# The products with the values: one burst of matmuls per two query tiles, in place of two parts in two steps

## The edit

Both parts of the products for two query tiles are issued in the step in which the first part stood (9, 13, 1, 5). The matmuls, their operands and their order among themselves stay the same; so do the waits ahead of the first part and the signal behind the last matmul.

```diff
-LAG_PV = (6, 7)
+LAG_PV = 6
...
-            def values(n, parity, two, part):
+            def values(n, parity, two):
...
-                if part == 0:
-                    pe.wait_ge(t_taken, n * GROUPS + groups_before(4 * two + 4))
-                    if two == 0:
-                        pe.wait_ge(act_took, n * FILLS + FILLS)
-                    if two % 2 == 0:
-                        at_least(pe, o_taken, n * 2 + two // 2)
-                    blocks = blocks[:two + 1]
-                else:
-                    blocks = blocks[two + 1:]
+                pe.wait_ge(t_taken, n * GROUPS + groups_before(4 * two + 4))
+                if two == 0:
+                    pe.wait_ge(act_took, n * FILLS + FILLS)
+                if two % 2 == 0:
+                    at_least(pe, o_taken, n * 2 + two // 2)
...
-                if part == 1:
-                    ins.then_inc(pv_done, 1)
+                ins.then_inc(pv_done, 1)
...
-                    for part in range(2):
-                        late = lagging(n, s, LAG_PV[part], cur, prev)
-                        if late and late[1] % 4 == 3:
-                            values(late[0], parity ^ late[2], late[1] // 4, part)
+                    late = lagging(n, s, LAG_PV, cur, prev)
+                    if late and late[1] % 4 == 3:
+                        values(late[0], parity ^ late[2], late[1] // 4)
```

## The program it belongs to

```python
s = jnp.einsum('bhid,bhjd->bhij', q * scale, k)
gm = jax.lax.stop_gradient(jnp.max(s, axis=-1, keepdims=True))   # over the whole row
p = jnp.where(causal_mask, 0.0, jnp.exp(s - gm))
num = jnp.einsum('bhij,bhjd->bhid', p, v)
out = num / (jnp.sum(p, axis=-1, keepdims=True) + EPS)
...
return out @ Wo + bo
```

## Baseline

| what | value |
| --- | --- |
| time, median of 3 runs (range) | 1492.64 us (1492.4 to 1494.19) |
| span of the profiled execution | 1489.1 us |
| the profiled execution's busy PE | 1433.6 us, 96% |
| busy DVE | 1140.6 us, 77% |
| busy ACT | 996.2 us, 67% |
| busy POOL | 661.8 us, 44% |
| products with the values (L997), 2688 records | 305.4 us, mean 358 ns |
| scores (L958 and L960), 2048 records | 845.4 us |
| chain that ended last | PE 85%, DVE 8%, ACT 2% |

### Its profile

The page is one execution under the profiler, slowest core; times in us unless marked ns, Lnnn a source line. Parts: engine busy times, 40 slices in busy tenths (PEclk is TensorE's granted clock), DMA queues, the critical chain, the costliest instruction groups (busy, mean ns, idle before and its releaser), DMA issues.

```text
span 1489.1 us, 31901 instructions
## 1 busy us (share of the span) xinstructions
PE 1433.6 (96%) x9308; PEld 1095.8 (74%) x9308; DVE 1140.6 (77%) x3289; ACT 996.2 (67%) x2630; POOL 661.8 (44%) x1107
## 2 busy tenths in 40 slices
PE   4899999999999999999999999999999999979998
PEld 3677777777777777777777777777777777758777
DVE  6877777777777777777777777777777777868886
ACT  3677767777777777776777777777777676663333
POOL 3444444444445544444444444554444444432222
PEclk8999999999999999999999999999999999998999
DMA  7444433343344444443334334444444333300000
GB/s 191 105 106 105 101 86 86 86 104 81 84 99 104 104 104 104 104 104 87 86 84 103 84 84 97 104 104 104 104 104 104 89 86 67 69 1 8 15 15 22
DMA packets 61877, 129.37 MB, mean 87 GB/s; under 512 B 11088, under 2 KB 33296, under 8 KB 61840
## 3 DMA queue, kind: packets, MB, share of 16 engines
q1 hardware_dynamic: 57616, 126.82, 36.1%
q10 hardware_dynamic: 4224, 2.10, 0.5%
HBM read 9.87 MB, written 2.10 MB: 8 GB/s over the span
## 4 chain that ended last, share of the span: by engine, by line
PE 85%; DVE 8%; issue 2%; ACT 2%; DMA 1%; SPq 1%; POOL 1%; ACTq 0%; DVEq 0%; POOLq 0%
PE o_ps L997 19%; PE s_ps L958 17%; PE t_ps L971 16%; PE s_ps L960 15%; PE m_ps L1010 4%; PE m_ps L929 4%; DVE neg_max L702 3%; PE m_ps L936 2%; PE m_ps L938 1%; PE m_ps L937 1%; PE t_ps L1128 1%; PE t_ps L1118 1%; DVE probsT L750 1%; ACT probs L517 1%; DVE stats L657 1%
## 5 line engine op out<-in xcount | busy, mean ns | idle before, releaser
L702 DVE TENSOR_REDUCE neg_max<-s_ps 128x1 f32<-128x1024 f32 x512 | 625.4, 1221 | 296.9 <-PE s_ps L960 289.3
L423 POOL TENSOR_TENSOR probs<-probs,rden 128x128 f32<-128x128 f32 x512 | 206.2, 403 | 681.7 <-DVE rden L724 681.7
L532 ACT COPY probsT<-t_ps 128x512 f32<-128x512 f32 (+3 forms) x768 | 345.8, 487 | 196.4 <-PE t_ps L971 194.1
L958 PE MATMUL s_ps<-kh_stack,q_stack 128*128 128x512 f32 x1024 | 441.3, 431 | 12.4 <-ACT probs L519 8.9
L960 PE MATMUL s_ps<-kl_stack,q_stack 128*128 128x512 f32 x1024 | 404.1, 395 | 0.0
L517 ACT ACTIVATE probs<-s_ps,neg_max 128x128 f32<-128x128 f32 (+6 forms) x448 | 312.6, 698 | 121.8 <-DVE neg_max L702 119.3
L971 PE MATMUL t_ps<-ident,probs 128*128 128x128 f32 x2304 | 334.7, 272 | 1.3 <-ACT probsT L532 1.3
L971 PEld LDWEIGHTS t_ps<-ident,probs 128*128 128x128 f32 x2304 | 281.0, 141 | 65.0 <-issue 1.4
L426 POOL TENSOR_SCALAR probs<-probs,rden 128x128 f32<-128x128 f32 (+6 forms) x448 | 311.7, 696 | 0.0
L997 PE MATMUL o_ps<-probsT,v 128*64 128x256 f32 (+1 forms) x2688 | 305.4, 358 | 0.8 <-ACT probsT L532 0.8
L958 PEld LDWEIGHTS s_ps<-kh_stack,q_stack 128*128 128x128 f32 x1024 | 193.3, 189 | 93.8 <-ACT probs L519 30.5
(11 more groups left out here) (129 smaller groups left out, 1381.8 us busy)
## 6 DMA issues: line engine op xcount, KB each, us to landing
kh_stack<-k_high SPq DMA_DIRECT2D x128, 256.0 KB, 4.4
kl_stack<-k_low SPq DMA_DIRECT2D x128, 256.0 KB, 5.6
q_stack<-q_high SPq DMA_DIRECT2D x64, 256.0 KB, 3.5
q_stack<-q_low SPq DMA_DIRECT2D x64, 256.0 KB, 4.9
xcur<-xT SPq DMA_DIRECT2D x31, 512.0 KB, 3.1
wcur<-in_L_attn_Wkv SPq DMA_DIRECT2D x64, 64.0 KB, 3.0
stream<-in_L_attn_x SPq DMA_DIRECT2D x4, 512.0 KB, 5.9
wcur<-in_L_attn_Wq SPq DMA_DIRECT2D x32, 64.0 KB, 3.7
```

The lines of the kernel that those rows point to most:

```text
L423: ins = nc.gpsimd.tensor_tensor(pr[:, 0:P], pr[:, 0:P], rden[:, s:s + 1].to_broadcast([P, P]), ALU.mult)
L532: nc.scalar.copy(buf[:, j0:j0 + k, tile_cols(t % 2)], t_ps[g % 2][:, 0:k * P].rearrange("p (j q) -> p j q", q=P))\
L702: nc.vector.tensor_reduce(neg_max[:, s:s + 1], s_ps[s % 2][:], AX.X, ALU.max, negate=True).then_inc(max_ready, 1)
L958: nc.tensor.matmul(s_ps[s % 2][:, half(c)], qs, kh_stack[parity][:, h, half(c)], start=True, stop=False)
```

## Forecast, written ahead of the run

PE was taken to bound the attention; new idle time of 2.7 us, less the old 0.22 and the gain of 1.1, made 1.4 us a pair, 44 us over 32: 1537 us, range 1505 to 1565.

## Timing with the edit

Run time went up by 2.6%.

The changed kernel takes 1532.64 us (median of 4 runs, 1532.07 to 1535.39) against 1493.41 us of the kernel before in the same comparison: a ratio of 1.0263, 95% interval 1.0248 to 1.0277. It is 39.2 us slower.

What follows compares the result with a forecast made beforehand.

Steps and rivals of the forecast that it cites:

- What bounds the kernel: In the attention, PE bounds the kernel: within a pair of 40.3 us its only idle time is 0.22 us.
- DVE's fixed list: From step 6 DVE must do its row maximum, k remainder, copy of heads, then step 7's maximum, before step 9's scores.
- The gain: One entry into a burst and one exit fewer, four times a pair: 0.2 to 0.35 us a burst, 1.1 a pair.
- The loss in steps 6 to 9: DVE's work and the scores take 6.2 us from step 6 to step 9, where PE has work for 4.6.
- The loss in steps 14 to 0: Step 0 waits 3.9 us from step 14, where PE has work for 3.1.
- Ahead of steps 12 and 13: Steps 12 and 13 lose another 0.3 us.
- The sum: New idle time 2.7 us, less 0.22 old idle time, less 1.1 gained: 1.4 us a pair, 44 us over 32.
- the old 0.22: PE's idle time of 0.22 us a pair in the kernel before, ahead of the scores of step 9.

## Afterwards

### Why the prediction was right

The main cause of the 39.2 us: the second half of the longest burst of value products (step 5 of the 16 steps of a pair of heads) had kept PE at work in step 6 while DVE caught up. Moved forward into step 5, it left DVE without scores for 3.37 us there, and then with more work than step 6 could hide. With that half alone put back, the kernel took 1493.55 us, 39.1 less. The other three bursts, whole in that run, come to about nothing together, because those of steps 1 and 9 gain 16.6 us and that of step 13 costs 18.0.

- **What bounds the kernel.** The forecast was that PE bounds the kernel before, with only 0.22 us idle in a pair of 40.3 us, and that after the change DVE's fixed list sets the time from step 6 to step 9. Both held. After the change the row maximum of step 6, the k remainder (k less its rounded copy), the copy of heads (the finished value products) and the row maximum of step 7 follow each other with no gap. The Trainium skill, TensorE: Matmul & The Clock Gate, section on the array's architectural detail, says that DVE takes its instructions strictly in order. The trace agrees: the burst that the copy of heads waits for ended at about 713.6 us, DVE was idle until 715.48, and the copy still ran at 717.61, because the maximum of step 6 stands before it. With the copy moved ahead of that maximum the kernel took 1514.44 us, 18.2 us less.
- **The gain.** A whole burst has one entry and one exit less than two parts, which the forecast put at 0.2 to 0.35 us, 1.1 us a pair. By the starts of the steps it was 0.31 to 0.43 us, 1.40 a pair, so the gain was put 0.3 us too low. With only the bursts of steps 1 and 9 whole the kernel took 1475.55 us against 1492.15 of the kernel before, 1.1% less.
- **The loss in steps 6 to 9.** The forecast counted 6.2 us from step 6 to step 9, along DVE's list, with work for PE of 4.6. It measured 6.08 us (714.36 to 720.44), 1.66 more than before in steps 7 and 8.
- **The loss in steps 14 to 0.** Forecast: 3.9 us from the scores of step 14 to those of step 0, with work for 3.1. It measured 3.88: scores, row maximum and exponentials of step 14, one behind the other. Putting this burst's second half back as well took off a further 18.0 us.
- **Ahead of steps 12 and 13.** The forecast had these two steps lose 0.3 us; steps 11 and 12, at whose end that wait shows, grew by 0.24.
- **The sum.** 1.4 us a pair were forecast and 1.30 measured. That is closer than its terms were, by luck: the gain was 0.3 us larger than forecast, and the loss (2.70 us, where 2.7 less the old 0.22 were forecast) 0.2 larger. The forecast multiplied by 32, where 30 pairs lost the full amount, and the first and the last together about 0.3 us. So 44 us forecast, 39.2 measured: 1537 and 1532.64.
- **What it did not see.** The largest new gap of PE, 1.05 us in step 7 for the k remainder, is not in the forecast, in which PE waits for exponentials alone. It hardly changed the sum, because that gap lies in the shadow of the same DVE list. With the k remainder moved ahead of the maximum the gap vanished, 32.2 us in all, but the kernel gained only 7.6 us (1525.08).

Another explanation would be ACT: its copy of the k product waits 2.0 us a pair behind the long burst, which could hold up the exponentials. Two runs speak against it. The move of the copy of heads left that wait as it was, at 59.8 us in all, and still gave 18.2 us back. And with the wait removed, by placing the k product ahead of the burst, the gaps behind step 6 did not shrink (1.05 and 0.59 us); the kernel took 1555.53 us, in part because the k product then waited for the q remainder.

What stays open: no run took both the copy of heads and the k remainder out of the way at once, so how much of the loss would be left with all bursts whole was not measured. With the copy alone moved, the kernel was still 22.3 us slower than before.

### What to carry to other kernels

Where two engines take turns on two buffers, work that needs neither buffer is worth as much by its place as by its length. Here the scores of a step wait for the exponentials of two steps before, so two successive steps of PE must together last as long as the other engines need for the first of them (3.9 us from the scores of step 14 to the end of their exponentials), and longer where those engines have other work in their lists. Merge such filler only where the steps behind it still add up to that: whole bursts in two of four places made this kernel 1.1% faster, in all four 2.6% slower. And a gap's named releaser is the first suspect only: before it is removed, ask what would end the stretch next.

### What the runs showed of the hardware

One entry into a burst of value products and one exit from it less saved 0.31 to 0.43 us a burst, more than the 0.2 to 0.35 worked out from single rows. The length of a burst cost nothing extra: in the kernel after, from the start of a burst to the start of the products behind it, 16, 24 and 32 records (two for each matmul of the code) took 1.66, 2.52 and 3.39 us, so eight more took 0.86 or 0.87 us, 0.11 each, as in the kernel before (0.87 us from a burst of 8 to one of 16).
